# Gram operands of 64 rows in a recommendation tower, in place of 128 rows of which 64 are zeros

## What was changed

`embT` gets 64 partitions in place of 128. The eight transfers of zeros, their two semaphores and TensorE's wait for them go. The Gram products read 64 rows of both operands. The columns, the number of products and their order stay. (`ZERO_PIECE` now only sets the size of a host array that nothing reads.)

```diff
-ZEROS_AFTER, W2_AFTER = ([3, 4, 5, 6], [8, 9, 10, 12]), 12
-ZERO_PIECE = TILE * FIELDS // len(ZEROS_AFTER[0])
+W2_AFTER = 12
+ZERO_PIECE = 16
...
-        embT = sb("embT", [128, 2, TILE * FIELDS])
+        embT = sb("embT", [DIM, 2, TILE * FIELDS])
...
-        zeros_in = [sem(f"zeros_in{i}") for i in range(2)]
...
-                for i in range(2):
-                    if s in ZEROS_AFTER[i]:
-                        at = ZERO_PIECE * ZEROS_AFTER[i].index(s)
-                        sp.dma_start(embT[DIM:128, i, at:at + ZERO_PIECE],
-                                     zeros.rearrange("(o n) -> o n", o=1).to_broadcast([128 - DIM, ZERO_PIECE]))\
-                          .then_inc(zeros_in[i], 16)
...
-            dst = embT[0:DIM, t % 2, :].rearrange("d (b f) -> d f b", f=FIELDS)[:, slots[0]:slots[-1] + 1:2, :]
+            dst = embT[:, t % 2, :].rearrange("d (b f) -> d f b", f=FIELDS)[:, slots[0]:slots[-1] + 1:2, :]
...
-                if t < 2:
-                    pe.wait_ge(zeros_in[t], 16 * len(ZEROS_AFTER[t]))
```

## What the kernel has to compute

```python
e = jnp.stack([tbl_0[ids[:, 0]], ..., tbl_38[ids[:, 38]]], axis=1)   # 512 x 39 x 64
gram = jnp.einsum('bfd,bgd->bfg', e, e)
z = gram[:, row, col]                       # row, col = triu_indices(39, k=1): 741
h = jnp.concatenate([z, dense_ctx], axis=1) # 757
h = jnp.maximum(h @ W_top1 + b_top1, 0.0)   # 512
h = jnp.maximum(h @ W_top2 + b_top2, 0.0)   # 256
y = h @ W_top3
```

## Baseline

| | before |
|---|---|
| device time, median of 3 | 170.59 us (168.7 to 171.46) |
| profiled execution, time and span | 169.07 us, span 167.3 us |
| TensorE matmul busy | 140.3 us (84%) |
| GpSimd busy | 100.0 us (60%) |
| ScalarE, VectorE busy | 90.4 us, 71.6 us |
| 97 gathers on GpSimd | 97.1 us busy, mean 1001 ns |
| Gram matmuls on TensorE | x512, 40.8 us busy |
| chain that ended last | POOL 57%, issue 18%, PE 18% |
| mean granted TensorE clock | 0.949 |

### One profiled run, no edit

How to read it: one execution, slowest core, us unless ns; L and a number is a source line. 1 busy time by engine, 2 the same in 40 slices (tenths; PEclk the granted TensorE clock), 3 DMA queues, 4 the chain that set the end, 5 groups by cost and what they waited for, 6 DMA issues and landing times.

```text
span 167.3 us, 3632 instructions
## 1 busy us (share of the span) xinstructions
PE 140.3 (84%) x1476; PEld 129.9 (78%) x1476; DVE 71.6 (43%) x137; ACT 90.4 (54%) x154; POOL 100.0 (60%) x107
## 2 busy tenths in 40 slices
PE   6769408998977798889979999599999089999895
PEld 2269307997967798779969999498999069999793
DVE  4594570996669278245093512424502023310000
ACT  3635805789999999975384534524615033322132
POOL 1578787777777777777777777777777400060000
PEclk9999975999999999999999999969999858999999
DMA  4789999599999920422198122211133200022000
GB/s 138 166 285 251 192 235 206 134 303 217 226 274 248 288 69 16 109 56 49 24 282 263 36 60 66 62 35 24 27 72 67 48 4 0 0 53 46 12 4 2
DMA packets 16830, 19.44 MB, mean 116 GB/s; under 512 B 10605, under 2 KB 11450, under 8 KB 16685
## 3 DMA queue, kind: packets, MB, share of 16 engines
q1 hardware_dynamic: 13437, 15.66, 35.5%
q0 software_dynamic: 3232, 3.28, 10.6%
q10 hardware_dynamic: 144, 0.26, 0.6%
HBM read 17.40 MB, written 0.00 MB: 104 GB/s over the span
## 4 chain that ended last, share of the span: by engine, by line
POOL 57%; issue 18%; PE 18%; DMA 4%; ACT 1%; ACTq 0%
POOL emb L378 57%; PE wide_ps L595 8%; PE gram_ps L571 6%; DMA idx<-ids 3%; DMA emb<-tbl,idx 1%; PE head_ps L605 1%; PE wide_ps L605 1%; ACT embT L443 1%; PE head_ps L612 1%; PE turn_ps L552 1%; ACT h L477 0%; PE turn_ps L548 0%; ACT y L443 0%; ACTq L392 0%
## 5 line engine op out<-in xcount | busy, mean ns | idle before, releaser
L378 POOL DMA_INDIRECT emb<-tbl,idx x97 | 97.1, 1001 | 33.8 <-issue 29.3
L521 PE MATMUL wide_ps<-shared,hot_words 125*128 125x192 bf16 x502 | 46.5, 251 | 6.3 <-ACT looked_up L443 4.8
L521 PEld LDWEIGHTS wide_ps<-shared,hot_words 125*128 125x128 bf16 x502 | 43.7, 98 | 8.5 <-issue 4.3
L571 PE MATMUL gram_ps<-embT 128*78 128x78 f32 x512 | 40.8, 243 | 3.0 <-ACT embT L443 2.3
L571 PEld LDWEIGHTS gram_ps<-embT 128*78 128x78 f32 x512 | 39.7, 160 | 4.2 <-issue 2.3
L443 ACT ACTIVATE embT<-turn_ps 64x512 f32<-64x512 f32 (+1 forms) x28 | 30.0, 1086 | 15.8 <-PE turn_ps L552 7.9
L423 DVE TENSOR_SCALAR hot_words<-chunk_of 125x768 bf16<-125x768 f16 (+1 forms) x73 | 25.5, 411 | 7.1 <-ACT chunk_of L460 7.1
L460 ACT ACTIVATE chunk_of<-ids_all,first_row 125x512 f16<-125x512 int32 x34 | 24.0, 715 | 8.0 <-DMA ids_all<-ids_hot 8.0
L595 PE MATMUL wide_ps<-zT,hot_words 128*128 128x128 f32 x224 | 26.3, 276 | 0.7 <-issue 0.7
L595 PEld LDWEIGHTS wide_ps<-zT,hot_words 128*128 128x128 f32 x224 | 25.5, 192 | 1.0 <-issue 1.0
L395 DVE COPY embT<-turn_ps 64x512 f32<-64x512 f32 x12 | 12.8, 1098 | 28.7 <-PE turn_ps L548 18.1
(11 more groups left out here) (22 smaller groups left out, 46.3 us busy)
## 6 DMA issues: line engine op xcount, KB each, us to landing
shared<-tbl SPq DMA_DIRECT2D x12, 224.0 KB
embT<-zeros SPq DMA_DIRECT2D x8, 312.0 KB, 8.2
ids_all<-ids_hot SPq DMA_DIRECT2D x3, 768.0 KB, 11.2
hot_words<-w SPq DMA_DIRECT2D x1, 1792.0 KB, 9.1
emb<-tbl,idx POOLq DMA_INDIRECT x97, 2.6
ids_all<-ids_hot SPq DMA_DIRECT2D x3, 512.0 KB, 6.7
shared<-tbl SPq DMA_DIRECT2D x5, 280.0 KB
w_sb<-w SPq DMA_DIRECT2D x1, 512.0 KB
```

Source lines behind the costliest of these rows:

```text
L378: pool.indirect_dma_start(out=emb[:, DIM * emb_row(t, f):DIM * (emb_row(t, f) + 1)], out_offset=None, in_=tables[ORDER[f]], in_offset=bass ...
L521: ins = nc.tensor.matmul(wide_ps[t // 2][:, PARTS_W * (t % 2):PARTS_W * (t % 2 + 1)], hot[:, s % AHEAD, k, TILE * t:TILE * (t + 1)], upper ...
L571: ins = nc.tensor.matmul(gram_ps[n % GRAM_BANKS][0:GW, GW * c:GW * (c + 1)], pair, pair, start=True, stop=True)
```

## On the chip

The kernel now needs 4.0% more time.

The changed kernel is slower: 176.34 us (175.09 to 177.54, four executions) against 170.05 us for the kernel before on the same chip. The ratio is 1.040, with a 95% interval of 1.027 to 1.053.

A forecast was written before the change was run, and what follows sets the result against it. GpSimd's gathers bound the end until 131 us, then TensorE alone from 136 us, with tile 3's Grams and layer 1. 170.6 + 8.5 + 1.7 + 4 - 0.5 = 184 us, taken as 180, range 168 to 187.

The forecast's parts named there:

- Direction and mechanism: TensorE's Grams: half the array's rows do not count as full activity, clock stays at or falls to 1.2 GHz; slower, chance 0.58.
- The last tile's Grams: Tile 3's 128 products at the end: about 19 us at half clock in place of 10.57, 8.5 us more.
- Layer 1 behind them: Layer 1 after tile 3's Grams: begins slow, about 1.7 us more.
- Tile 2's Grams: Before the last gather: 8 us longer, eating TensorE's 3.82 us wait and passing on about 4 us.
- the theory: All Grams: with half the rows at work the clock stays at 1.2 GHz, or falls to it, in long runs.
- The removed transfers: GpSimd's gathers: without about 2.5 MB of zero DMA some may get shorter, 0.5 us saved.
- A product's own length: Gram products on TensorE: they keep their 78 columns, so none was expected to get shorter.
- The sum: Whole kernel: 170.6 + 8.5 + 1.7 + 4 - 0.5 = 184 us, taken as 180.
- The step down from 184 to 180: Whole kernel: lowered from 184 to 180 us because the clock would hardly be low throughout.

## Looking back

### Why the prediction was right in its direction and its main term, and wrong in others

The main cause: the last 128 Gram products start just after TensorE has waited for the last gather (3.8 us before, 5.1 us after the change), so they start at 1.2 GHz; with 128 rows the clock is back at 2.4 GHz some 3 us later and they take 10.57 us, with 64 rows it stays at 1.2 GHz to the end and they take 17.31 us. Giving 64 rows to those products alone, with all zeros still transferred, took 176.89 us against 168.91 us for the kernel before. The longer wait is not the reason: with 64 rows in the first three tiles and 128 in the last, the wait was 5.0 us and the last Grams still returned to 2.4 GHz and took 11.04 us. With unused full-height products in the wait, to keep the clock up, the changed kernel took 166.98 us and the kernel before 166.93 us, though two of the ten executions of the first took 174 us.

**Direction and mechanism.** It was said that half the rows at work do not count as full activity and the clock stays at 1.2 GHz. It did: granted clock 0.50 through 17.3 us of products without a gap. The Trainium skill, page TensorE: Matmul & The Clock Gate, section What's actually happening, says that the default state is throttled and that activity releases it. By that sentence alone these Grams would have been released, as those of the kernel before were; the measurement decides, and here a TensorE that was busy throughout, with 64 rows, was not released.

**The last tile's Grams: +8.5 us forecast, +6.74 us measured.** The step was right, its size too large. It doubled 75 ns a product, taken from a short group of 48 in 3.58 us. In one run of 128 at full clock a product took 9.15/128 = 71 ns, and at half clock 17.31/128 = 135 ns, which is 1.89 times as long and not twice.

**Layer 1 behind them: +1.7 us forecast, +1.83 us measured** (8.29 against 6.46 us for its first 56 products in the timeline). Right. Of this 0.89 us returned where a wait of 0.66 us between two blocks of layer 1 vanished, which was not forecast.

**Tile 2's Grams: 8 us longer and 4 us passed on, forecast; nothing of it measured.** This step failed: the theory had the clock fall in long runs of Grams too, and in no trace did it. 96 products of tile 1 took 6.91 us before and after, at 1.00. Those of tile 2 even started at full clock in the profiled execution, 3.55 us for the first 48 against 5.18 us before, so TensorE waited longer for the last gather, 5.10 against 3.82 us. With 64 rows in the first three tiles alone the kernel took 169.04 us against 168.91 us, ratio 1.005 (0.999 to 1.010). In every trace with 64 rows in tile 2 its Grams found the clock at 1.00. What they would pass on if they found it low, as the 128-row ones of the kernel before did (0.57), is not shown.

**The removed transfers: -0.5 us forecast, none seen at the end.** Their 2.5 MB are gone (19.44 to 16.88 MB). The 97 gathers took 997 in place of 1001 ns on the mean, 96.7 in place of 97.1 us in all, which is near the forecast, but the last one started at 129.93 us in place of 129.74. With the clock kept up, the kernel took 166.98 us without the transfers and 166.93 us with them.

**A product's own length.** It was said that no product gets shorter with fewer rows, and none did: with the clock up, 128 products took 9.15 us with 64 rows and with 128. The Trainium skill, same page, section LDWEIGHTS (loading the stationary operand), says that a weight load takes its time by columns and not by contraction rows. The trace agrees: the median Gram weight load was 150 ns with 128 rows and 147 ns with 64.

**The sum.** The terms made 184 us, and 180 was taken from them because the clock would hardly be low throughout. It was low throughout the last tile and nowhere else that counted, and the time was 176.3 us: the 4 us of tile 2 and 1.8 us of the Grams were too much, and the 0.9 us that returned in layer 1 were not foreseen. The step down from 184 to 180 was a guess and no term of the sum; that it went the right way was luck.

### What to carry to other kernels

When half of the contraction rows are empty, ask what state TensorE's clock is in when those products start. Behind a wait that let it drop, rows of zeros bought 6.7 us here on 128 products and cost nothing that these runs show, because they neither lengthen a product nor, in this kernel, delay a gather; where the products found the clock up, as the 64-row products of the first three tiles did in the traces but for the start of tile 0, they bought nothing that these runs show. The other cure is to remove the start at the low clock: full-height products without use in the wait ahead of the stretch brought both kernels to 167 us, from 168.9 us before. For the kernel with 64 rows that did not hold in every execution: two of ten took 174 us, for a reason that stays open, and none of ten with 128 rows did. So rows of zeros are the safer choice here, alone or with the added products.

### What was not expected

The clock depends on its own past. At 64 rows a stream ran at 1.00 where it was found there (96 products in 6.91 us, 128 in 9.15 us) and at 0.50 where that was found (128 in 17.31 us): the same instructions, two speeds, neither of which they left in the traces. Why a stream that does not raise the clock can hold it is not shown. One place looks like an exception. After the change, TensorE waits 5.74 us for a gather until 52.3 us, tile 0's first Grams start at 0.50 as well and the clock rises about a microsecond into them (a row of the timeline, then TensorE by stretch):

```profile
52.32 1.11 PE L545 MATMUL turn_ps<-ident,emb 128*128 128x128 f32 x4 [5.74 <-DMA emb<-tbl,idx]
```

```profile
53.00:57.00 4.00, 4.00 (x27) 0.50 0.13 21
57.00:58.00 1.00, 1.00 (x8) 0.50 0.07 14
58.00:59.00 1.00, 1.00 (x15) 0.81 0.72 113
```

From 53 to 57 us those are almost all one-hot products of 125 rows, dense, and ahead of the last tile's Grams there were none. The changed kernel with the added products shows the same at that place (0.59 in the stretch from 57 to 58 us, then 1.00). So the rise there may have been earned by the taller products before; no run here tested it alone.
